# Cross-attention and quantized FFN: another source for three broadcasts, another place for the down matrix's scales

**Profile.** The page is one execution under the profiler, slowest core; times in us unless marked ns, Lnnn a source line. Parts: engine busy times, 40 slices in busy tenths (PEclk is TensorE's granted clock), DMA queues, the critical chain, the costliest instruction groups (busy, mean ns, idle before and its releaser), DMA issues.

```text
span 158.3 us, 1867 instructions; the slowest of 8 cores (152.2 to 158.3 us)
## 1 busy us (share of the span) xinstructions
PE 115.2 (73%) x648; PEld 57.6 (36%) x648; DVE 116.8 (74%) x158; ACT 96.9 (61%) x94; POOL 22.5 (14%) x31
## 2 busy tenths in 40 slices
PE   0376767830699790396997699699749999899991
PEld 0464232520673230132433234343323453454540
DVE  0367889930899840845995996899199899999952
ACT  3035986999008129996647729557975986636500
POOL 1200070410069996000000000000000000000000
PEclk9996999996599999659999999999999999999999
DMA  3899999609999999999999999999999999990011
GB/s 113 226 247 334 333 314 321 241 13 198 267 300 315 288 283 276 282 312 240 229 227 222 241 225 247 233 244 242 240 245 245 226 231 207 226 202 28 2 66 66
DMA packets 11689, 35.61 MB, mean 225 GB/s; under 512 B 1568, under 2 KB 2976, under 8 KB 11680
## 3 DMA queue, kind: packets, MB, share of 16 engines
q1 hardware_dynamic: 11392, 35.43, 86.8%
q10 hardware_dynamic: 288, 0.07, 0.4%
HBM read 33.66 MB, written 1.84 MB: 224 GB/s over the span
## 4 chain that ended last, share of the span: by engine, by line
DMA 37%; ACT 17%; PE 13%; DVE 11%; POOL 9%; issue 8%; SPq 4%; DVEq 0%; ACTq 0%; POOLq 0%
DMA raw<-in_packed 20%; PE ps L862 11%; DMA wdq<-in_ctx 9%; ACT nibs L459 7%; DVE wdq L667 7%; ACT nibs L454 4%; DMA s_bc<-s_store 4%; DMA s_store<-s_parts 4%; SPq L326 3%; POOL ln L397 2%; ACT hT L481 2%; POOL late L381 2%; DVE nibs L649 1%; POOL sc L407 1%; PE ps L884 1%
## 5 line engine op out<-in xcount | busy, mean ns | idle before, releaser
L667 DVE TENSOR_TENSOR wdq<-nibs,s_bc 128x2048 f16<-128x2048 int16 (+4 forms) x64 | 75.5, 1231 | 7.3 <-DMA s_bc<-s_store 7.3
L862 PE MATMUL ps<-wdq,xT 128*128 128x512 f16 (+1 forms) x288 | 61.8, 375 | 24.0 <-DVE wdq L667 24.0
L454 ACT ACTIVATE nibs<-raw 128x2048 int16<-128x2048 int32 (+3 forms) x20 | 31.8, 1589 | 33.9 <-DMA raw<-in_packed 27.6
L862 PEld LDWEIGHTS ps<-wdq,xT 128*128 128x128 f16 x288 | 28.3, 103 | 56.3 <-issue 21.7
L459 ACT CAST nibs<-raw 128x2048 int16<-128x2048 int32 (+3 forms) x20 | 31.3, 1563 | 0.0
L862 PE MATMUL ps<-wdq,hT 128*128 128x512 f16 x132 | 29.5, 379 | 0.4 <-DVE wdq L667 0.3
L862 PEld LDWEIGHTS ps<-wdq,hT 128*128 128x128 f16 x132 | 12.6, 98 | 15.2 <-DVE wdq L667 1.4
L691 DVE TENSOR_TENSOR late<-late 128x512 f16<-128x512 f32 (+2 forms) x7 | 3.9, 565 | 11.5 <-ACT late L473 11.5
L649 DVE TENSOR_SCALAR nibs<-nibs 128x2048 int16<-128x2048 int16 (+3 forms) x20 | 11.6, 582 | 0.8 <-ACT nibs L459 0.8
L430 ACT ACTIVATE wdq<-wdq,cst 128x1024 int32<-128x1024 f32 (+1 forms) x9 | 10.1, 1142 | 3.0 <-DMA wdq<-in_ctx 2.9
L810 PE MATMUL ps<-ones 128*128 128x128 f16 x88 | 6.8, 250 | 6.4 <-DMA x<-in_x 6.4
(11 more groups left out here) (79 smaller groups left out, 62.0 us busy)
## 6 DMA issues: line engine op xcount, KB each, us to landing
raw<-in_packed SPq DMA_DIRECT2D x28, 512.0 KB, 12.4
s_bc<-s_store SPq DMA_DIRECT2D x20, 512.0 KB, 15.3
wdq<-in_ctx SPq DMA_DIRECT2D x7, 512.0 KB, 12.6
late<-in_scales SPq DMA_DIRECT2D x2, 512.0 KB, 12.8
s_store<-s_parts SPq DMA_DIRECT2D x2, 512.0 KB, 7.2
raw<-in_packed SPq DMA_DIRECT2D x4, 256.0 KB, 9.7
raw<-in_packed SPq DMA_DIRECT2D x4, 192.0 KB, 13.7
x<-in_x SPq DMA_DIRECT2D x1, 512.0 KB, 5.5
```

The lines of the kernel that those rows point to most:

```text
L454: nc.scalar.activation(nibs[:, u % NIB_SLOTS, 0, 0:flat(u)], src, ACT.Copy, scale=1.0 / 16, bias=-7.5 / 16).then_inc(high_ok, 1)
L667: nc.vector.tensor_tensor(dst, src, by, ALU.mult).then_inc(weighed, 1)
L862: ins = nc.tensor.matmul(ps[:, acc_bank(u), 0:n], turned[:, row, tile + kk, :], w, start=(first and kk == 0), stop=(last and kk == chi - 1))
```

**Old kernel.**

| | before |
|---|---|
| time, median (range) of 3 runs | 159.61 us (159.53 to 168.33) |
| the profiled execution's own time | 160.06 us |
| its span on the slowest core (core 7) | 158.3 us (all cores: 152.2 to 158.3) |
| busy: TensorE, VectorE, ScalarE, GpSimd | 115.2, 116.8, 96.9, 22.5 us |
| bytes moved by DMA on the core | 35.61 MB, mean 225 GB/s |
| packed load, issue to landing (median) | 12.4 us |
| broadcast of scales, issue to landing (median) | 15.3 us |

**Reference program.**

```python
def reference(x, ctx, x1_scale, x1_zp, x2_scale, x2_zp, w1, s1, w2, s2, w3, s3):
    # fake_quant(v) = (clip(round(v / s + z), 0, 255) - z) * s
    x = x + fake_quant(layernorm(x)) @ fake_quant(ctx)      # 128x1024 by 1024x1024 on a core
    y = layernorm(x)
    # dequant_q40: a byte holds two signed 4-bit values; 64 neighbours share a float scale
    W1, W3 = dequant_q40(w1, s1, 2752, 1024), dequant_q40(w3, s3, 2752, 1024)
    W2 = dequant_q40(w2, s2, 1024, 2752)
    return x + (silu(y @ W1.T) * (y @ W3.T)) @ W2.T
```

**Patch.** The broadcasts of units 0 to 2 read the split block straight from `s_parts` in SBUF, as soon as it is split; block 0's store to the scratch is issued behind them. The others read the scratch as before. The down matrix's scales (block 2) are loaded later, behind unit 3's broadcast, into the space of `aT`, which the attention has left by then; they are no longer scaled by GpSimd but go the way of block 0: their greatest value at unit 1 of VectorE, the powers at units 3 to 6, the high part on ScalarE at unit 7, the low part on VectorE after unit 8; the store is issued behind unit 11's broadcast. The Newton step of the second layernorm moves from GpSimd to VectorE, and GpSimd's clearing of the pads moves ahead.

```diff
@@ -290,33 +293,43 @@
                 load_half(u, 0)
                 load_half(u, 1)
 
+            def split_ready(b):
+
+                sp.wait_ge(s_hi_ok, NIBS * (b + 1))
+                if b == 1:
+                    sp.wait_ge(s_lo_ok, NIBS)
+                else:
+                    sp.wait_ge(s_lo0_ok, NIBS if b == 0 else 2 * NIBS)
+
             def spread(u):
 
-                b = scale_slot(u)[1]
-                sp.wait_ge(s_stored[b], 16)
+                quad, b = scale_slot(u)
+                if u < RAW_SLOTS:
+                    split_ready(b)
+                else:
+                    sp.wait_ge(s_stored[b], 16)
                 if u >= S_SLOTS:
 
                     sp.wait_ge(weighed, weighed_to(u - S_SLOTS, 1, 1))
-                quad, b = scale_slot(u)
                 r0 = scale_row(quad, u % 2 if u < UP_UNITS else DOWN[u - UP_UNITS][1])
-                src = s_store[b:b + 1, r0:r0 + S_STEP * (S_ROWS - 1) + 1:S_STEP, :].rearrange("b p n -> p b n")
+                rows = slice(r0, r0 + S_STEP * (S_ROWS - 1) + 1, S_STEP)
+                if u < RAW_SLOTS:
+                    src = s_parts[rows, b:b + 1, :, :].rearrange("p b j n -> p b (j n)")
+                else:
+                    src = s_store[b:b + 1, rows, :].rearrange("b p n -> p b n")
                 sp.dma_start(s_bc[:, u % S_SLOTS, :, :].rearrange("p j n -> p (j n)"),
                              src.to_broadcast([S_ROWS, S_COPIES, NIBS * PIECES * BANK])
                              ).then_inc(s_spread[u % S_SLOTS], 16)
 
             def store_scales(b):
 
-                sp.wait_ge(s_hi_ok, NIBS * (b + 1))
-                if b == 0:
-                    sp.wait_ge(s_lo0_ok, NIBS)
-                else:
-                    sp.wait_ge(s_lo_ok, NIBS * b)
+                split_ready(b)
                 rows = slice(0, scale_rows(b))
                 sp.dma_start(s_store[b, rows, :], s_parts[rows, b, :, :].rearrange("p j n -> p (j n)")
                              ).then_inc(s_stored[b], 16)
 
             def load_scales(b, rows):
-                sp.dma_start(s_raw[0:rows, b, :, :], scales[0:rows, b, :, :]).then_inc(scales_in[b], 16)
+                sp.dma_start(s_cells(b)[0:rows, :, :], scales[0:rows, b, :, :]).then_inc(scales_in[b], 16)
 
             sp.dma_start(x2[:, :], x).then_inc(x_in, 16)
             load_scales(0, P)
@@ -324,21 +337,23 @@
             ctx_rows = ctx_in.rearrange("(k p) n -> p k n", p=P)
             for i, (t, c0, c1) in enumerate(CTX_PARTS):
                 sp.dma_start(ctx_land[:, t, c0:c1], ctx_rows[:, t, c0:c1]).then_inc(ctx_in_s[i], 16)
-            load_scales(UP_BLOCKS, P)
             load_unit(0)
             load_unit(1)
             load_unit(RAW_SLOTS - 1)
-            store_scales(0)
             for u in range(RAW_SLOTS):
                 spread(u)
+            store_scales(0)
             for u in range(RAW_SLOTS, NU):
                 load_unit(u)
                 spread(u)
                 if u == RAW_SLOTS + 1:
                     store_scales(1)
-                if u == RAW_SLOTS + 3:
+                if u == UP_UNITS - 1:
                     store_scales(UP_BLOCKS)
                 if u == RAW_SLOTS:
+
+                    sp.wait_ge(attn_done, 2)
+                    load_scales(UP_BLOCKS, P)
                     sp.dma_start(ident16[:, :], ident16_in).then_inc(ident16_in_s, 16)
             for i, (par, c0, c1) in enumerate(OUT_PARTS):
...
 pool
-            pool.wait_ge(rstd_ok, 1)
-            link(nc.gpsimd.tensor_tensor(l(TMP), l(RSTD), l(VAR), ALU.mult))
-            link(nc.gpsimd.tensor_tensor(l(TMP), l(TMP), l(RSTD), ALU.mult))
-            link(nc.gpsimd.tensor_scalar(l(TMP), l(TMP), -0.5, 1.5, ALU.mult, ALU.add))
-            link(nc.gpsimd.tensor_tensor(l(RSTD), l(RSTD), l(TMP), ALU.mult))
-            nc.gpsimd.tensor_tensor(l(SAR), l(RSTD), k(SA), ALU.mult).then_inc(inner_ok, 1)
-            nc.gpsimd.tensor_tensor(l(SHR), l(RSTD), k(SH), ALU.mult).then_inc(inner_ok, 1)
...
-            scale(UP_BLOCKS)
-            scales_lo(UP_BLOCKS)
...
 act
+            def direct_scales_hi(b, nib):
+
+                act.wait_ge(fac_ok, 1 if b == 0 else 2)
+                act.wait_ge(scales_in[b], 16)
+                nc.scalar.activation(s_parts[:, b, nib, 0:BANK].bitcast(BF16), s_cells(b)[:, nib, :], ACT.Copy,
+                                     scale=k(scale_factor(b, nib))).then_inc(s_hi_ok, 1)
...
                     take_apart(u + NIB_LEAD)
-                if u == 0:
-                    scales_hi(2)
+                if u == 7:
+                    for nib in range(NIBS):
+                        direct_scales_hi(UP_BLOCKS, nib)
...
 dve
+            def direct_scales_lo(b, nib):
+
+                dve.wait_ge(fac_ok, 1 if b == 0 else 2)
+                dve.wait_ge(s_hi_ok, NIBS * b + nib + 1)
+                nc.vector.scalar_tensor_tensor(s_parts[:, b, nib, BANK:2 * BANK], s_cells(b)[:, nib, :],
+                                               k(scale_factor(b, nib)), s_parts[:, b, nib, 0:BANK].bitcast(BF16),
+                                               ALU.mult, ALU.subtract).then_inc(s_lo0_ok, 1)
...
-            greatest(UP_BLOCKS)
...
-            dve.wait_ge(std_ok, 2)
-            nc.vector.reciprocal(l(RSTD), l(STD)).then_inc(rstd_ok, 1)
+            inverse_std(1)
+            dve.wait_ge(outer_ok, 2)
+            nc.vector.tensor_tensor(l(SAR), l(RSTD), k(SA), ALU.mult).then_inc(inner_ok, 1)
+            nc.vector.tensor_tensor(l(SHR), l(RSTD), k(SH), ALU.mult).then_inc(inner_ok, 1)
             weigh_nibble(1, 1)
-            hold_powers(1)
+            greatest(UP_BLOCKS)
...
                 weigh(u, 1, 0, NIBS)
+                if u == 6:
+                    hold_powers(1)
+                    dve.wait_ge(sc_ok, 2)
+                    nc.vector.tensor_scalar(k(FACD_LOW), k(I2), 2.0 ** -LOW_SHIFT, None, ALU.mult).then_inc(fac_ok, 1)
+                if u == 8:
+                    for nib in range(NIBS):
+                        direct_scales_lo(UP_BLOCKS, nib)
```

More of the change, by code:

```diff
@@ L66 @@
 S_BLOCKS = UP_BLOCKS + 1
-SCALE_COLS = S_BLOCKS * NIBS * BANK
+SCALE_COLS = UP_BLOCKS * NIBS * BANK
 S_ROWS = 16
@@ L164, in build @@
         silu_a = late[:, h_cols + 2 * BANK:h_cols + 4 * BANK].rearrange("p (s n) -> p s n", s=2)
-        s_raw = late[:, 0:SCALE_COLS].rearrange("p (b j n) -> p b j n", b=S_BLOCKS, j=NIBS)
+        s_raw = late[:, 0:SCALE_COLS].rearrange("p (b j n) -> p b j n", b=UP_BLOCKS, j=NIBS)
         xn = late[:, SCALE_COLS:SCALE_COLS + D]
+        s_raw_down = aT[:, :, :, :].rearrange("p i k t -> p (i k t)").bitcast(F32).rearrange("p (j n) -> p j n", j=NIBS)
         ctx_land = wdq[:, 2:4, :, :, :].rearrange("p s i j n -> p (s i j n)").bitcast(F32) \
@@ L211, in build @@
         s_stored = [sem(f"s_stored{b}") for b in range(S_BLOCKS)]
-        rstd_ok = sem("rstd_ok")
         inner_ok = sem("inner_ok")
@@ L260, in scale_factor, with s_cells @@
             return (I2, FACD_LOW)[nib]
+        def s_cells(b):
+            return s_raw[:, b, :, :] if b < UP_BLOCKS else s_raw_down
         def flat(u):
@@ L374, in scale @@
             def scale(b):
-                pool.wait_ge(fac_ok, 1 if b < UP_BLOCKS else 2)
+                pool.wait_ge(fac_ok, 1)
                 pool.wait_ge(smax_ok, b + 1)
@@ L380, in scale @@
                     factor = sc[rows, scale_factor(b, nib):scale_factor(b, nib) + 1]
-                    nc.gpsimd.tensor_tensor(s_raw[rows, b, nib, :], s_raw[rows, b, nib, :],
+                    nc.gpsimd.tensor_tensor(s_cells(b)[rows, nib, :], s_cells(b)[rows, nib, :],
                                             factor.to_broadcast([scale_rows(b), BANK]), ALU.mult).then_inc(s_scaled, 1)
@@ L386, in scales_lo @@
                 rows = slice(0, scale_rows(b))
-                pool.wait_ge(s_scaled, NIBS * b)
+                pool.wait_ge(s_scaled, NIBS)
                 for nib in range(NIBS):
                     pool.wait_ge(s_hi_ok, NIBS * b + nib + 1)
-                    nc.gpsimd.tensor_tensor(s_parts[rows, b, nib, BANK:2 * BANK], s_raw[rows, b, nib, :],
+                    nc.gpsimd.tensor_tensor(s_parts[rows, b, nib, BANK:2 * BANK], s_cells(b)[rows, nib, :],
                                             s_parts[rows, b, nib, 0:BANK].bitcast(BF16), ALU.subtract).then_inc(s_lo_ok, 1)
@@ L394, in _ @@
             scales_lo(1)
-            pool.wait_ge(rstd_ok, 1)
-            link(nc.gpsimd.tensor_tensor(l(TMP), l(RSTD), l(VAR), ALU.mult))
-            link(nc.gpsimd.tensor_tensor(l(TMP), l(TMP), l(RSTD), ALU.mult))
-            link(nc.gpsimd.tensor_scalar(l(TMP), l(TMP), -0.5, 1.5, ALU.mult, ALU.add))
-            link(nc.gpsimd.tensor_tensor(l(RSTD), l(RSTD), l(TMP), ALU.mult))
-            nc.gpsimd.tensor_tensor(l(SAR), l(RSTD), k(SA), ALU.mult).then_inc(inner_ok, 1)
-            nc.gpsimd.tensor_tensor(l(SHR), l(RSTD), k(SH), ALU.mult).then_inc(inner_ok, 1)
+            pool.wait_ge(x_turned, 2)
```

(39 more changed lines are left out.)

**After the run.** The kernel now needs 1.6% more time.

The changed kernel is slower: 161.85 us (median of 4 runs, 161.51 to 162.67) against 159.57 us for the kernel before in 4 runs beside it; the ratio is 1.0164, 95% interval 1.0109 to 1.022. (Some executions of any of these kernels are slower as a whole, with one half of the chip behind the other, and the ratios leave them out, so they are not quite the quotients of the medians.) The profiled execution took a span of 160.1 us on its slowest core, core 4; the others lie at 150.0 to 159.5.

A forecast was written before the change was run, and what follows sets the result against it. The prediction took transfers to set the pace later, so only the DMA engines' idle time from 27 to 40.2 us could be won: 159.6 - 5.4 + 0.8 for held-back loads = 155.0 us, between 151.0 and 158.5.

The forecast's parts named there:

- allowance for two loads: SyncE's loads of units 12 and 13, held behind the third store: 0.8 us given back, queued transfers covering most.
- until about 99: SyncE's order: unit 12's load, issued at 91.76 us before, stands behind the third store until about 99 us.
- gain of 5.4 us: DMA engines, 27 to 40.2 us: share 0.59 leaves 0.41 x 13.2 = 5.4 us idle, filled by broadcasts, store and unit 3's load.
- The first step: Front of the kernel: broadcasts start about 6.3 us earlier, VectorE's first weighing moves from 40.17 to about 34.5 us.
- way to slower: Queue dry about 4 us at each of two waits, SBUF broadcasts some 2 us longer: 164.2 us; slower by over 2% 0.08.
- ScalarE's wait of 6.2 us behind GpSimd: Wait for GpSimd's down scales at 58.12 us goes; VectorE could gain some 12 us, the end not by that much.
- the band within 2%: Whole kernel: time within 2% of the kernel before, chance 0.22.

**Why the prediction was wrong.**

It forecast 155.0 us (151.0 to 158.5), as 159.6 - 5.4 + 0.8; the kernel took 161.85 us. In this sum 159.6 is the kernel before, 5.4 the idle time of the DMA engines that the earlier broadcasts were to fill, and 0.8 an allowance for two loads that are held back later. Both terms failed: the gain did not come, and the loss was about 2 us, which gives the result its sign.

**What made the kernel slower: the hold, a stretch in which SyncE, which issues every transfer in one order, stands at a store that is not ready. It was allowed at 0.8 us.** The prediction saw it: the down scales' store waits for VectorE's low parts after unit 8, unit 12's load stands behind the store and unit 13's behind the broadcast after it. It held that the transfers already queued would cover most of this. They did not. SyncE issued nothing for 13.7 us, unit 12's load went out at 99.55 instead of 91.76 us, the DMA engines' share of 90 to 100 us fell to 0.65, and VectorE, which had been 0.25 us ahead when it began unit 10, was 1.78 us behind at unit 11, because ScalarE waited for unit 12's words before it finished what VectorE needed next: a turn of 2.0 us, against 0.8 in the sum. (ScalarE's own starts turn by 3.8 us, from 1.98 ahead at unit 11 to 1.78 behind at unit 12, since ScalarE had run ahead of VectorE.) Over all eight cores the median time from ScalarE's start on unit 10 to its start on unit 19 is 53.71 us against 51.66, also 2.0 us more.

The cause is shown by taking it away. With the down scales split two units earlier and stored one unit earlier, so that the store was ready at 84.6 us and unit 12's load left at 90.58, the hole was gone, with 4.9 us of the hold left, and the kernel was level with the one before (ratio 1.0032, 0.9972 to 1.0091, against 1.0164, 1.0109 to 1.022, with the hold). The difference of 1.3% is about 2.1 us, and it is all of the measured loss that these runs resolve. The two ratios come from different sets of runs, each beside its own runs of the kernel before. With only the down scales' new way, and the hold in it, the ratio was 1.0228 (1.008 to 1.0376); with only the new broadcasts, and no hold, 0.9983.

The error in method: unit 12's load was said to wait "until about 99", which was right (99.55), but its cover was taken as sure without a count. SyncE's last issues before the hold, 1 MB of words and 0.5 MB of scales, ended at 85.4 us; with what was queued ahead of them they lasted to about 96 us, while the hold lasted to 99.2: the slice of 92 to 96 us still moved 264 GB/s, the next one 51. A smaller cost stood at nothing in the sum: the split of the down scales, moved from GpSimd, now takes 1.33 us of ScalarE and 1.41 us of VectorE between the weighing of units 8 and 9, and VectorE's lead shrinks there from 0.92 us (92.04 against 92.96) to 0.25 us (100.52 against 100.77).

**The gain of 5.4 us, from the idle share of 27 to 40 us, did not come.** The first step holds: the weighing began at 34.84 us, where the prediction had 34.5. (The first broadcast was issued 7.06 us earlier, at 26.35 against 33.41, but VectorE could start 8.5 us after it instead of 6.8; the strongest way to slower that was named had put this difference at some 2 us.) That 0.41 of 13.2 us of idle DMA time can be turned into earlier completion does not. The share did rise, to 0.96, and the rate there from 165 to 235 GB/s; but from 40 to 50 us the rate fell from 282 to 200. From 27 to 50 us the kernel before moved 13 x 165 + 10 x 282 kB, about 4.97 MB; the changed one moved 13 x 235 + 10 x 200, about 5.06 MB, and 0.5 MB of these are the down scales, which the kernel before had loaded ahead of this window. SyncE's order shows where it stuck; first the kernel before, then the changed one:

```profile
27.05 0.33 SPq L315 DMA_DIRECT2D s_store<-s_parts  x1
33.41 1.83 SPq L303 DMA_DIRECT2D s_bc<-s_store  x3
35.28 2.10 SPq L286 DMA_DIRECT2D raw<-in_packed  x2
37.42 0.59 SPq L303 DMA_DIRECT2D s_bc<-s_store  x1
38.05 0.65 SPq L342 DMA_DIRECT2D ident<-in_ident  x1
38.74 1.10 SPq L286 DMA_DIRECT2D raw<-in_packed  x2
```

```profile
26.35 3.35 SPq L320 DMA_DIRECT2D s_bc<-s_parts  x3
29.80 2.20 SPq L328 DMA_DIRECT2D s_store<-s_parts  x1
32.05 4.11 SPq L289 DMA_DIRECT2D raw<-in_packed  x2
39.20 0.55 SPq L320 DMA_DIRECT2D s_bc<-s_store  x1
39.79 0.60 SPq L332 DMA_DIRECT2D aT<-in_scales  x1
40.43 0.43 SPq L357 DMA_DIRECT2D ident<-in_ident  x1
40.91 3.44 SPq L289 DMA_DIRECT2D raw<-in_packed  x2
```

The broadcasts leave 7.1 us earlier. But the store now queues behind them, 9.4 us from issue to landing instead of 6.3, and unit 3's broadcast, which reads what it stores, holds SyncE until 39.20 us: it leaves 1.8 us later than before, and unit 4's load 2.2 us later (40.91 against 38.74), though its slot of `raw` had been free since 29.76. Much of the lead is handed back from here on: ScalarE starts unit 4 at 54.61 us against 59.64, unit 5 at 61.23 against 63.55, and unit 6 at 67.59 against 68.19; in the median of the eight cores the lead at unit 6 is gone (66.7 against 66.4), long before the hold begins at 85 us. The Trainium skill, "DMA: Bandwidth & Descriptors", section "Two DMAs through the same engine are not ordered", says that the issuing engine must wait on the first DMA's completion semaphore before it issues a DMA that depends on it. The program does so, and the traces show what this wait costs: 9.4 us here, and 8.4 us at the third store in a run that moved it behind the loads of units 12 and 13. That the broadcasts are no gain is shown by the run that made only that part of the change: ratio 0.9983 (0.9896 to 1.0071), where 5.4 us would be 0.966. That the order of issue is the reason for it was read from the traces and not tried by itself, so this cause stays open; the low rates of the slices of 28 to 36 us, 205 and 215 GB/s while the broadcasts read SBUF, may have a share in it (the kernel with only the new broadcasts moved 240 GB/s from 28 to 36 us).

**That ScalarE's wait of 6.2 us behind GpSimd would not pay in full** was right. The DMA engines are busy from 50 us on (shares of 1.01 and more up to 140 us in both kernels, but for 90 to 110 us in the changed one), and ScalarE's starts on units 6 to 11 are 5.9 to 7.7 us apart in every kernel here. The wait went, GpSimd's busy time fell by 15 us, and no kernel without it was resolvably faster than the one before; ScalarE waits for the words instead, 29.8 us in all against 27.6 before.

**What the prediction did not see:** the late load of the down scales stops VectorE at unit 1 for 7.95 us. It sounds like the cause and isn't. With the down scales' greatest value taken behind unit 3 instead of unit 1, and the hold left in place, the ratio was 1.0163 (1.0018 to 1.0309), against 1.0164; with the hold gone too, taking that wait away brought 0.7%, inside the overlap of two intervals.

**The way to slower** was named rightly in its first half: the queue runs dry at the third store. It had 164.2 us, since it kept the gain of 5.4 us and took two dry spells of 4 us and slower broadcasts on top; there was no gain, and one hole, with a turn of 2.0 us. The loss of 1.6% lies in the band within 2%, which had a chance of 0.22, though its interval reaches to 2.2%.

**What to carry to other kernels.**

One issuing engine with one order is a chain like any other. When a store that waits for a late result is put into it, list what stands behind it, and count the bytes still queued against the length of the hold before calling it covered. Idle time of the DMA engines is not a gain by itself: here their share from 27 to 40 us rose from 0.57 to 0.96 and brought none. Compare the issue times of the loads behind it, not the share. And where a transfer that depends on another follows it in the same order, make the first one ready several transfers ahead; moving a few loads in front only moves the hole.

**What the runs showed of the hardware.**

A DMA busy share near 1 doesn't fix a rate. In the changed kernel the engines were 0.95 busy at 200 GB/s from 40 to 50 us and 1.03 busy at 262 GB/s from 80 to 90 us. A price per byte worked out from one busy stretch doesn't carry to another here.

Issuing can take long behind other transfers: the two halves of unit 3's load took SyncE 4.11 us, issued right behind three broadcasts and a store, against 0.80 us for a pair of equal size at 84 us.

After a gap, TensorE can lose time on top of the gap, by its clock. In the changed kernel it was idle for 3.92 us before unit 11's 24 matmuls of 512 columns:

```profile
107.61 5.34 PE L873 MATMUL ps<-wdq,xT 128*128 128x512 f16 x24 [0.39 <-DVE wdq L670]
114.12 0.64 PE L895 MATMUL ps<-ident,late 128*128 128x128 f16 x8 [1.16 <-ACT hT L483]
118.68 7.44 PE L873 MATMUL ps<-wdq,xT 128*128 128x512 f16 x24 [3.92 <-DVE wdq L670]
```

They took 7.44 us instead of 5.34. The granted clock was 0.50, the level of 1.2 GHz, from 117 to 122 us, and 1.00, the level of 2.4 GHz, from 124 us. Before, after a gap of 3.25 us, the clock stood at 1.00 and the matmuls kept their pace. The Trainium skill, "TensorE: Matmul & The Clock Gate", section "Wait — 56ns, not 53.3ns?", gives 426.7 ns from start to start at 512 columns on the low level and 215.7 ns on the high one; 5.34 us for 24 is 222 ns each, 3% above the second, and 7.44 us is 310 ns each, between the two. The two kernels were 1.78 us apart when VectorE began to weigh this unit (117.31 against 115.53) and 1.87 us apart at VectorE's last step (156.99 against 155.12), so the slower matmuls added at most 0.1 us to the loss.
